# Weight casts to bf16 in 256 small pieces, 160 of them issued between the weight loads of the projections and 96 paced over attention

**Trace summary.** How to read it: one execution, slowest core, us unless ns; L and a number is a source line. 1 busy time by engine, 2 the same in 40 slices (tenths; PEclk the granted TensorE clock), 3 DMA queues, 4 the chain that set the end, 5 groups by cost and what they waited for, 6 DMA issues and landing times. The chain is left out here.

```text
span 5604.9 us, 66205 instructions; the slowest of 8 cores (5536.3 to 5604.9 us)
## 1 busy us (share of the span) xinstructions
PE 4882.7 (87%) x24376; PEld 2133.9 (38%) x24864; DVE 971.6 (17%) x1953; ACT 1400.9 (25%) x1641; POOL 284.0 (5%) x402
## 2 busy tenths in 40 slices
PE   6999999999999322456999999689989998998998
PEld 2444444444444111122333333234434443443443
DVE  0000000000000111112222111123222332323233
ACT  0000000000000211345888888502100210110021
POOL 2110011001100000000000000000000000000000
PEclk9999999999999666778999999899999999999999
DMA  9656234223420999997322111384585458457544
GB/s 144 101 79 111 49 55 74 49 49 63 68 49 19 126 133 139 130 134 133 101 81 89 62 62 70 99 249 127 173 265 176 144 177 257 127 176 256 159 147 155
DMA packets 352196, 680.77 MB, mean 121 GB/s; under 512 B 51984, under 2 KB 228112, under 8 KB 339472
## 3 DMA queue, kind: packets, MB, share of 16 engines
q0 software_dynamic: 155488, 241.20, 27.6%
q1 hardware_dynamic: 187184, 418.53, 24.7%
q10 hardware_dynamic: 9216, 16.78, 1.2%
HBM read 752.71 MB, written 152.31 MB: 161 GB/s over the span
## 5 line engine op out<-in xcount | busy, mean ns | idle before, releaser
L639 PE MATMUL psd<-wt,act 128*128 128x512 bf16 x8015 | 1794.2, 382 | 128.9 <-DMA wt<-wo_b 98.1
L213 PE MATMUL pa<-x_bf,w_bf 128*128 128x512 bf16 x6022 | 1327.3, 380 | 56.8 <-DMA w_bf<-wk 46.3
L458 ACT ACTIVATE pt_sb<-ps_s 128x1024 bf16<-128x1024 f32 (+3 forms) x1280 | 1082.0, 894 | 660.4 <-PE ps_s L413 656.3
L639 PEld LDWEIGHTS psd<-wt,act 128*128 128x128 bf16 x8192 | 805.1, 99 | 1105.1 <-issue 161.8
L429 PE MATMUL ps_av<-pt_sb,v_sb 128*128 128x512 bf16 (+3 forms) x2492 | 684.9, 357 | 463.7 <-DVE pt_sb L485 457.4
L213 PEld LDWEIGHTS pa<-x_bf,w_bf 128*128 128x128 bf16 x6144 | 600.5, 98 | 782.9 <-issue 65.8
L413 PE MATMUL ps_s<-q_sb,k_sb 128*128 128x512 bf16 (+3 forms) x2480 | 686.3, 357 | 51.4 <-DMA v_sb<-v_scr 15.9
L429 PEld LDWEIGHTS ps_av<-pt_sb,v_sb 128*128 128x128 bf16 x2560 | 243.8, 100 | 719.1 <-issue 521.2
L485 DVE TENSOR_TENSOR pt_sb<-pt_sb,mask_sb 128x256 bf16<-128x256 bf16 x512 | 144.0, 289 | 1968.0 <-ACT pt_sb L458 1964.5
L213 PE MATMUL pa<-w_bf,x_bf 128*128 128x512 bf16 x2007 | 440.0, 379 | 2.2
L413 PEld LDWEIGHTS ps_s<-q_sb,k_sb 128*128 128x128 bf16 x2560 | 194.5, 99 | 469.1 <-issue 412.7
(11 more groups left out here) (48 smaller groups left out, 774.6 us busy)
## 6 DMA issues: line engine op xcount, KB each, us to landing
wt<-wo_b SPq DMA_DIRECT2D x256, 512.0 KB, 4.1
wt<-wff_b SPq DMA_DIRECT2D x256, 512.0 KB, 3.7
x_bf<-xt_p POOLq DMA_DIRECT2D x64, 512.0 KB, 18.2
w_bf<-wq POOLq DMA_DIRECT2D x128, 256.0 KB, 11.4
wo_b<-wo POOLq DMA_DIRECT2D x32, 1024.0 KB, 49.6
rbc<-rec_scr SPq DMA_DIRECT2D x32, 1024.0 KB, 5.3
wff_b<-wff POOLq DMA_DIRECT2D x32, 1024.0 KB, 51.1
r_sb<-x_q POOLq DMA_DIRECT2D x16, 2048.0 KB, 31.2
```

Of the source, the lines that this page charges most:

```text
L213: mm = e.matmul(pa[j % 4][:, sub, :], lhsT, rhs, start=(dc == 0), stop=(dc == DC - 1))
L458: e.activation(out=pt_sb[n % NPT][:, :, s:512], in_=ps_s[n % 2][:, :, s:512], func=AF.Exp, scale=ISQ).then_inc(s_exp, 1)
L639: mm = e.matmul(psd[4 * (oc % 2) + ts][:], act[g % 2][:, ts, f, :], wt[w % NWR][:, f % 4, :], start=(f == 0), stop=stop)
```

**Timings so far.**

| what | value |
|---|---|
| three timed runs | 5592.51, 5597.85 (median), 5682.72 us |
| the profiled execution | 5607.04 us, its slowest core's span 5604.9 us |
| spans of the 8 cores | 5536.3 to 5604.9 us |
| TensorE matmul busy | 4882.7 us (87%) |
| ScalarE, VectorE, GpSimd busy | 1400.9, 971.6, 284.0 us |
| chain that ended last | TensorE 30% of the span, of it 29% at the line of the dense products; DMA 3% |
| casts to wo_b | 32 DMAs of 1024 KB, median 49.6 us from issue to landing |
| casts to wff_b | 32 DMAs of 1024 KB, median 51.1 us from issue to landing |
| loads of wq slabs | 128 DMAs of 256 KB, median 11.4 us from issue to landing |

**Reference program.**

```python
# x: (4, 4096, 4096) f32; 32 heads and 8 KV heads of 128
q, k, v = x @ Wq + bq, x @ Wk + bk, x @ Wv + bv      # split into heads; k, v repeated 4 times
attn = softmax(q @ k.T / sqrt(128) + causal_mask) @ v
x = layernorm(x + attn @ Wo + bo)
x = layernorm(x + x @ W.T + bias + sum_n((x @ lora_A[n].T) @ (lora_B[n] * coef[n]).T))
```

**Modification.** The 64 casting DMAs become 256, each of a quarter of the size (256 rows by 512 columns of f32 in, 256 KB of bf16 out), in the same order, at most 4 in flight as before. The first 160 are issued in "qkv", one behind each piece of weight slabs 4 to 13; the last 96 in "attn", each behind a wait for a count of finished pairs, which spreads them evenly over the 1280 pairs. The final wait for all casts stays at the end of "attn".

```diff
--- before.py
+++ after.py
@@ -160,6 +160,19 @@
     s_eva = sem("s_eva")
     s_evd = sem("s_evd")
     s_st = [sem(f"s_st{i}") for i in range(4)]
+
+    casts = [(src, dst, oc, f2) for src, dst in ((wo, wo_b), (wff, wff_b)) for oc in range(NOC) for f2 in range(16)]
+    NCQ = 160
+    NCS = 4
+    s_cast = [sem(f"s_cast{i}") for i in range(NCS)]
+
+    def cast_piece(e, i):
+        src, dst, oc, f2 = casts[i]
+        if i >= NCS:
+            e.wait_ge(s_cast[i % NCS], 16 * (i // NCS))
+        e.dma_start(out=dst[oc, :, f2 * 2:f2 * 2 + 2, :],
+                    in_=src[f2 * 256:(f2 + 1) * 256, oc * 512:(oc + 1) * 512].rearrange(
+                        "(f p) n -> p f n", p=128)).then_inc(s_cast[i % NCS], 16)
 
     def wait_piece(e, kind, seq, dc2):
         i = load_no[(kind, seq, dc2)]
@@ -190,6 +203,8 @@
                     e.dma_start(out=w_slab[seq % 2][:, 2 * dc2:2 * dc2 + 2, :],
                                 in_=wten[wk_][rows, idx * 512:idx * 512 + 512].rearrange(
                                     "(c p) n -> p c n", p=128)).then_inc(s_ldp[i % NLS], 16)
+                    if seq >= 4:
+                        cast_piece(e, (seq - 4) * 16 + dc2)
 
         def pe_qkv(e):
             seen = set()
@@ -334,23 +349,14 @@
     def s_range(qt, p):
         return 128 * (p - 4 * qt) if p >= 4 * qt else 0
 
-    NCS = 4
-    s_cast = [sem(f"s_cast{i}") for i in range(NCS)]
-
     with nc.Block("attn") as block:
         def pool_attn(e):
-            i = 0
-            for src, dst in ((wo, wo_b), (wff, wff_b)):
-                for oc in range(NOC):
-                    for f8 in range(4):
-                        if i >= NCS:
-                            e.wait_ge(s_cast[i % NCS], 16 * (i // NCS))
-                        e.dma_start(out=dst[oc, :, f8 * 8:f8 * 8 + 8, :],
-                                    in_=src[f8 * 1024:(f8 + 1) * 1024, oc * 512:(oc + 1) * 512].rearrange(
-                                        "(f p) n -> p f n", p=128)).then_inc(s_cast[i % NCS], 16)
-                        i += 1
+            rest = range(NCQ, len(casts))
+            for n, i in enumerate(rest):
+                e.wait_ge(s_av, n * NPAIR // len(rest) + 1)
+                cast_piece(e, i)
             for j in range(NCS):
-                e.wait_ge(s_cast[j], 16 * (i // NCS))
+                e.wait_ge(s_cast[j], 16 * (len(casts) // NCS))
 
         def sp_attn(e):
             def load_group(g):
```

**Effect.** Run time went down by 7.8%.

The change makes the kernel faster: 5157.9 us (median of 4 executions, 5155.65 to 5160.76), a ratio of 0.922 to before with a 95% interval of 0.920 to 0.924. The profiled execution's cores have spans of 5140.6 to 5156.5 us.

A forecast was written before the change was run, and what follows sets the result against it. The prediction took the DMA engines, not TensorE, to set the pace in early attention. From 5598 us it took 528 won, then added 90 for attention and 15 for the projections: 5175 us, between 5095 and 5290 us.

The forecast's parts named there:

- The chain of waits: Early attention: TensorE waits 457 us for VectorE's mask; VectorE waits 289.5 us for denominators and 172.4 us for reciprocals, behind casts.
- The most that can be won: Early attention, 1790 to 2630 us: ScalarE's 322 instructions need 312 us at the later rate, so at most 528 us.
- The part given back in attention: Attention: the 96 remaining pieces still hold VectorE at some round trips through DRAM, costing 60 to 120 us.
- The fear: First query tile in attention: a piece in flight lengthens a short group's DRAM round trip, holding VectorE some microseconds.
- the sum of 5175 us: Whole kernel: 5598 - 528 + 90 + 15 = 5175 us.
- The loss in the projections: Projections: DMA share becomes about 0.67; only the first slab with casts may stop TensorE, for 10 to 20 us.
- The way to end slower that was named: Projections: weight pieces queue behind cast waits, stopping TensorE some 60 us for each of ten slabs, about 5780 us; slower 0.02.

**Why the prediction was right, and which of its terms were not.**

**The main cause.** Before, the casts stood as a lasting backlog on the DMA engines over early attention, and every group's denominators, which go through DRAM twice, had to get through it; VectorE, which works in order, waited 462 us for them and for their reciprocals, and TensorE waited 457 us for VectorE's mask. The change ends the backlog: the same work takes 402 us in place of 860. With one wait added to the kernel before, so that its 64 large casts come one per 20 pairs of attention, and nothing else changed, the kernel took 5200.8 us (ratio 0.928), 408 us less than before. That is the pacing by itself, and it is nearly all of the 437 us that the change won (5595.3 to 5157.9 us).

**The chain of waits was read rightly.** The prediction said that the DMA engines set the pace there and that the small transfers of the denominators stand behind the casts. The trace after bears it out: the 32 KB of denominators land in 2.5 us (median) in place of 16.3, and VectorE's waits for them and for the reciprocals fall from 462 to 13 us. More of that round trip lay ahead of the load: before, SyncE waited 304 us in 15 waits for the stores of the denominators to land until it could issue their loads, and 77 us after the change. What was short is not the rate of bytes: with all 256 small pieces paced in attention, core 0 moved 164 GB/s in early attention, against 134 before, and did the work in 415 us. The Trainium skill, page "DMA: Bandwidth & Descriptors", section "Issuing engines are not separate DMA queues", says that transfers issued by different engines all run on the same 16 DMA engines and interleave; this trace agrees, as GpSimd's and SyncE's queues together filled the 16 engines (77.7% and 22.3%, from 1840 to 2640 us) and SyncE's small loads slowed down.

**Which part of the change did it was not told apart.** The prediction spoke of taking 160 of 256 pieces out of attention and spreading the rest, and gave no price to each. The runs do. Pacing alone, with the 64 large pieces in attention, took 5200.8 us; small pieces, paced and all in attention, took 5167.8 and 5169.9 us, so the size is worth some 32 us there. Moving 160 of them is worth some 11 us more, which is no more than the kernel before differed between the sessions (5595.3, 5604.9 and 5609.3 us). The small size without pacing or moving took 5473.5 us, 131 us under before; large pieces in the places of the change took 5152.7 and 5158.1 us, so with most casts moved away and the rest paced, size adds nothing. The 160 moved and the 96 left without pacing took 5308.4 us. Moving all 256 into the projections also removes the backlog, and took 5177.2 us. What must go is the queue that stands, and there is more than one way to it.

**The most that can be won, put at 528 us, was about 50 us too high.** It set the 840 us from 1790 to 2630 against their count of ScalarE's instructions at the later rate. But TensorE was still at the projections until 1826 us, and the first score comes at 1840; in those 50 us there was nothing to win. Counted from the first score, the 394 instructions of 860 us need 394 x 280 / 289 = 382 us, so 478 us could be won.

**The part given back in attention, put at 60 to 120 us, was too high.** It is 402 - 382 = 20 us on core 0, of which the 96 paced pieces are 14 (11 on the mean of the eight cores): with no cast in attention the same stretch took 388 us. The fear was that a piece in flight lengthens the round trip of a short group. It does a little (the denominators land in 3.8 us with 256 paced pieces, in 2.5 to 3.0 with 96 or none), but VectorE asks for them some 13 us after it copied them out, and most of the delay passes unseen. These two errors, 50 and 70 us, went against each other; that the sum of 5175 us came within 17 us of the measured time is in part luck.

**The loss in the projections was of the right kind and somewhat too large.** Their DMA share was put at 0.67 and is 0.66. They were to lose 10 to 20 us at the first slab with casts, which has half the time of the others to load. Attention starts 7.4 us later on core 0 (1847.9 against 1840.5) and 3 us later on the mean of the eight cores (1844.5 against 1841.5), and the only new waits of TensorE for a slab are 9.1 us between 600 and 900 us, where that slab is. The way to end slower that was named, weight pieces stuck behind the casts, exists but is small: loads of wq slabs land in 17.2 us in place of 11.4, with a slab ahead to cover it. With all 256 pieces in the projections those waits are 23.3 us.

**The sum from the trace of core 0:** 457.4 us won between the first and the last score product (1743.9 to 1286.5), less 7.4 us lost ahead of it and 1.6 us behind it, makes the 448.4 us by which its span is shorter.

**What to carry to other kernels.**

Bulk transfers whose data is needed only much later should be let out at the pace of the work that they run beside, and never all at once: one wait on a count of finished work was worth 408 us here, with size and place unchanged. If they must all stay there, smaller pieces help a little more (32 us here). Look for the small round trips that share the DMA engines with them, since an engine that works in order, as VectorE here, passes their latency on to the engines that wait for it. To bound such a gain, compare stretches that hold the same work by their instruction counts, and begin them where the stage begins.

**What the runs showed of the hardware that was not expected.**

What a standing queue on the DMA engines cost here is latency, not bandwidth: at a share of 0.78 in early attention the same work took 415 us, against 388 at 0.38, while at 0.96 with a standing queue it took 860, and the core moved fewer bytes in a microsecond (134 GB/s against 164 at 0.78). In that queue the size of a piece, or the amount in flight that goes with it, mattered: with four casts of 256 KB in flight the denominators landed in 7.7 us, with four of 1 MB in 16.3, at nearly the same share (0.98 and 0.96). Why is open; a run that keeps the large pieces and lowers only their number in flight was not made.

Issuing took longer too. For one group of query tile 0, SyncE's issue of the four stores of the denominators (start, duration, what), before and then after:

```profile
1988.77 6.48 SPq L384 DMA_DIRECT2D den_scr<-den_sb  x4
...
1924.82 1.27 SPq L390 DMA_DIRECT2D den_scr<-den_sb  x4
```

The four took 6.48 us to issue beside the standing casts, and 1.27 us without them. In the six groups between 1925 and 2250 us before, it was 5.20 to 8.29 us; after, between 1848 and 2250 us, it was 1.27 to 2.60 us.
